# A decoder on eight NeuronCores: the ends of a top-32 attention, value rows moved into it, experts split up, and filler matmuls

## The chip, the cores and the metric

One Trainium2 chip, all 8 cores. Time is the device time in microseconds (us) of the slowest core; lower is better. Cores 0 to 3 (die 0) compute batch 0 and cores 4 to 7 (die 1) batch 1. The four cores of a batch do the same work up to the last three stages, where each takes a quarter of the rows, and they never exchange data: the time is that of the core that happens to be latest.

## The reference, cut to what matters

The reference is a decoder of four layers of attention, context attention and feed-forward on x of (2, 512, 128), everything in float32. The changed parts are these.

```python
# layer 0 attention: causal, 16 heads of 8;  layer 1 attention: 16 heads of 8, relative bias
scores = q @ k.T * 8 ** -0.5 + rel_bias          # (16, 512, 512)
keep   = scores >= 32nd largest of the row       # top 32 of 512 keys
x = x + (softmax(where(keep, scores, -inf)) @ v * head_gates) @ Wo + bo
# layers 1 and 2, context attention on 77 context rows (layer 2: two blocks, 16 heads of 64, rotary q and k)
# layer 2 feed-forward, "bit": rows rounded to 8 bits, weights to -1, 0, 1
h = gelu(bitlinear(x, w1, b1)); x = x + bitlinear(h, w2, b2)
# layer 3 feed-forward, linear experts: per expert e only w_in[e].T @ w_out[e].T is needed
```

## The kernel before

Each stage is a region: a block with one instruction stream for each engine, ordered by semaphores, and all engines meet at its end. The order of the work inside a region is written out by hand.

**normalise** (lines 122 to 233) scales the rows and transposes them. Ahead of its transposes TensorE runs three 128x512 matmuls that compute nothing (line 211).

**stacked_heads** (lines 374 to 458) makes q, k and v of an attention with 8 wide heads, in four groups of 128 columns: per group three 128x512 matmuls (q, k, v), VectorE takes q, ScalarE takes k and v and rounds q and k, VectorE adds the rounding parts (lines 439 and 446). It serves layer 0 and layer 1 ("l1").

**causal_attention** (line 461 on) is layer 0's attention: 64 units (head, 128 rows). Scores come one unit ahead, transposes 5 units behind, and value matmuls in a burst after each 16 units. It isn't edited, but it stands right behind stacked_heads.

**top_attention** (lines 659 to 960) is layer 1's. 64 units u of (group of 4 heads, tile of 128 rows, head), in one software pipeline over steps i. For unit u: TensorE places the relative bias and adds the scores in one of 4 banks (lines 700 and 706), ScalarE copies them (905), VectorE finds the largest 8 (801), GpSimd marks them (876), TensorE subtracts a bar from the bank (712), VectorE finds the next 8 (807), GpSimd and TensorE bar these too (885, 718), VectorE finds 8 more, replaces them and finds the last 8 (813, 814, 820). After each 4 units VectorE works out the smallest value that is kept (`smallest`, lines 827 to 836). LATE = 7 steps behind, ScalarE makes the mask of the keys below it and shifts the scores (`prepare`, lines 921 and 924), TensorE transposes both into one of 2 banks (`turn`, 728 and 731), ScalarE takes the exponential (932), and 4 steps later TensorE multiplies with the values (`values`, 746). Per group of 16 units the sums are divided (`take`, `turn_out`, `divide`); after the last one the rows are transposed (782), multiplied with Wo, each product followed by the output bias as a matmul of one row (787, 788), and added to x (866).

**bit_feed_forward** (lines 2099 to 2316): TensorE runs 16 expert products of the next layer ahead of the transposes of x (`multiply_experts(0)`, line 2746), and 16 more between the two linear layers. GpSimd scales and rounds each of the four tiles of the hidden layer (lines 2268 to 2278, seven operations a tile), TensorE transposes it and multiplies it (2152, 2160), VectorE adds it to x (2211).

**project** and **paired_context_attention** (lines 236 and 1294) make q, k, v of a context attention and run it, over 8 pairs of heads.

## Time and profile before

| | us |
|---|---|
| median of 3 runs (lowest, highest) | 1171.45 (1161.41, 1212.61) |
| the profiled execution's own time | 1177.91 |
| its span on the slowest core (4) | 1176.1 |
| spans of cores 0 to 7 | 1167.3, 1151.6, 1153.7, 1163.8, 1176.1, 1175.4, 1174.9, 1174.6 |
| busy on core 4: TensorE, VectorE, ScalarE, GpSimd | 1006.3, 673.5, 603.0, 471.2 |

The profiled execution takes 1.8 us more than the span of its slowest core. A granted TensorE clock of 1.00 is 2.4 GHz and 0.50 is 1.2 GHz. On core 4 top_attention runs from 182.4 to 454.2 us of the span and bit_feed_forward from 1088.6 to 1114.2.

### The profile page before, as it was taken

What the parts mean: (1) busy time and instruction counts of PE and PEld (TensorE: products, weight loads), DVE (VectorE), ACT (ScalarE), POOL (GpSimd) and SP (SyncE); (2) the same over time, 40 slices, a digit from 0 to 9 for tenths busy, and PEclk for the clock granted to TensorE, in tenths of its full rate; (3) what the DMA queues carried; (4) which work ended last, traced back from release to release, by engine and by line L of the source; (5) the groups of instructions that cost most, each with busy time, mean ns of one, the idle gap of its engine ahead of it and who ended that gap; (6) DMA issues with size and microseconds to landing.
All of it is one profiled execution on the core that took longest, in us unless ns stands there. A gap on an engine that the chain in (4) does not pass through costs nothing. (4 is left out here: it accounts for less than half of the span.)

```text
span 1176.1 us, 15501 instructions; the slowest of 8 cores (1151.6 to 1176.1 us)
## 1 busy us (share of the span) xinstructions
PE 1006.3 (86%) x4961; PEld 551.9 (47%) x4961; DVE 673.5 (57%) x1805; ACT 603.0 (51%) x1278; POOL 471.2 (40%) x469
## 2 busy tenths in 40 slices
PE   6997687888888857889979999988999999898755
PEld 2554352444444434546634445565444445564634
DVE  4674566999999933831266444572653332753445
ACT  3684223788888850443215777134075664152331
POOL 5121005888888812610036444341542332620401
PEclk9599797899999956899989999999887888899665
DMA  2400704000000001600010000020400000004000
GB/s 80 125 1 15 237 0 143 1 1 1 1 1 1 1 1 33 200 1 1 1 53 1 1 1 1 1 72 1 125 1 1 1 1 1 1 1 143 1 1 3
DMA packets 8290, 36.91 MB, mean 31 GB/s; under 512 B 913, under 2 KB 1425, under 8 KB 6802
## 3 DMA queue, kind: packets, MB, share of 16 engines
q1 hardware_dynamic: 8210, 35.93, 10.2%
q8 instruction: 40, 0.66, 0.2%
q14 instruction: 40, 0.33, 0.1%
HBM read 35.86 MB, written 0.07 MB: 31 GB/s over the span
## 5 line engine op out<-in xcount | busy, mean ns | idle before, releaser
L1097 DVE CUSTOM_DVE_ANT_0 w_e<-bank,key_add 128x512 f32<-128x512 f32 x128 | 86.9, 682 | 133.2 <-PE bank L1006 133.1
L1087 POOL TENSOR_SCALAR w_e<-w_e,xn 128x512 f32<-128x512 f32 x128 | 87.5, 695 | 141.4 <-DVE xn L1105 141.1
L195 POOL TENSOR_TENSOR rstd<-spread,minus_half 128x4 f32<-128x4 f32 (+1 forms) x18 | 17.5, 974 | 311.8 <-DVE spread L164 220.6
L876 POOL TENSOR_SCALAR t_first<-t_s,t_best 128x512 bf16<-128x512 f32 x64 | 100.1, 1563 | 50.9 <-PE bank L718 23.6
L885 POOL TENSOR_SCALAR t_second<-t_s,t_best 128x512 bf16<-128x512 f32 x64 | 100.1, 1565 | 0.0
L1133 ACT ACTIVATE w_et<-bank 128x512 f32<-128x512 f32 x128 | 70.3, 594 | 53.4 <-PE bank L1015 53.4
L1123 ACT ACTIVATE w_e<-w_e,xn 128x512 f32<-128x512 f32 x128 | 90.8, 715 | 1.5 <-DVE xn L1097 1.5
L1015 PEld LDWEIGHTS bank<-const_sb,w_e 128*128 128x128 f32 x512 | 59.6, 148 | 53.9 <-issue 29.4
L211 PE MATMUL bank<-const_sb 128*128 128x512 f32 x96 | 58.7, 759 | 30.3 <-DMA const_sb<-in_constants 7.6
L1006 PE MATMUL bank<-arena 64*128 64x512 f32 x256 | 79.2, 701 | 2.9 <-PEq L261 1.9
L1015 PE MATMUL bank<-const_sb,w_e 128*128 128x128 f32 x512 | 75.9, 296 | 0.5 <-ACT w_et L1133 0.4
L700 PE MATMUL bank<-arena,const_sb 128*128 128x512 f32 x128 | 71.2, 640 | 3.1 <-PEq L388 2.9
L310 POOL TENSOR_TENSOR arena<-rope_part,rope_swapped 128x512 f32<-128x512 f32 x48 | 62.2, 1320 | 22.9 <-DVE rope_swapped L333 22.3
L1027 PE MATMUL bank<-w_et,v 128*64 128x512 f32 x224 | 66.1, 671 | 0.0
L231 ACT ACTIVATE xn_t<-bank 128x256 f32<-128x256 f32 (+1 forms) x11 | 4.0, 365 | 101.1 <-PE bank L216 101.1
L295 ACT ACTIVATE v<-bank 128x512 f32<-128x512 f32 (+1 forms) x20 | 11.9, 596 | 83.4 <-PE bank L282 83.4
L1746 PE MATMUL bank<-xn_t,arena 128*128 128x512 f32 (+1 forms) x98 | 49.5, 628 | 3.6 <-ACT hid L1813 1.9
L1761 PEld LDWEIGHTS bank<-arena,hid 128*128 128x128 f32 (+1 forms) x392 | 46.6, 192 | 12.4 <-issue 5.7
L1761 PE MATMUL bank<-arena,hid 128*128 128x128 f32 (+1 forms) x392 | 48.8, 278 | 3.2 <-DVE hid L1860 1.8
L728 PE MATMUL bank<-const_sb,t_s 128*128 128x128 f32 x256 | 42.9, 295 | 8.7 <-ACT t_low L921 7.1
L801 DVE MAX8 t_best<-t_s 128x8 f32<-128x512 f32 x64 | 43.6, 681 | 11.3 <-ACT t_s L905 11.0
L905 ACT ACTIVATE t_s<-bank 128x512 f32<-128x512 f32 x64 | 37.7, 588 | 23.8 <-PE bank L706 23.8
(394 smaller groups left out, 2273.5 us busy)
## 6 DMA issues: line engine op xcount, KB each, us to landing
arena<-in_ffn SPq DMA_DIRECT2D x8, 1024.0 KB, 10.5
arena<-in_relative SPq DMA_DIRECT2D x16, 448.0 KB, 10.8
arena<-in_cross SPq DMA_DIRECT2D x8, 896.0 KB, 12.5
arena<-in_self SPq DMA_DIRECT2D x8, 512.0 KB, 8.2
small_sb<-in_early SPq DMA_DIRECT2D x1, 1945.5 KB, 14.1
arena<-in_ffn SPq DMA_DIRECT2D x4, 409.0 KB, 6.6
small_sb<-in_late SPq DMA_DIRECT2D x1, 1504.5 KB, 7.6
arena<-in_first SPq DMA_DIRECT2D x1, 1030.0 KB, 9.6
```

Source lines behind the costliest of these rows:

```text
L310: nc.gpsimd.tensor_tensor(dst, rope[2][:, n % RING, :nd], rope[3][:, n % RING, :nd], ALU.add).then_inc(sig["rope_done"].sem, sig["rope_don ...
L700: nc.tensor.matmul(s_bank[u % NS][:], flip, bias(4 * g + j, qt), start=True, stop=False)
L876: nc.gpsimd.tensor_scalar(first_mask[:, u % 2, :], s_sb[:, u % NW, :], best[:, u % NL, 7:8], None, ALU.is_ge).then_inc(sig["first_masked"] ...
L885: nc.gpsimd.tensor_scalar(second_mask[:, u % 2, :], s_sb[:, u % NW, :], best[:, u % NL, 15:16], None, ALU.is_ge).then_inc(sig["second_mask ...
L1006: nc.tensor.matmul(s_bank[(u + h) % NS][:], q[rows(h), p, qt * P:(qt + 1) * P], k[rows(h), p, :], start=True, stop=True).then_inc(sig["s_d ...
L1015: ins = nc.tensor.transpose(t_bank[u % NT2][:, c * P:(c + 1) * P], e_sb[:, u % NE, c * P:(c + 1) * P], ident)
L1027: ins = nc.tensor.matmul(o_bank[rows(h), :], v[:, c, at:at + 64], e_t[:, (2 * p + h) % NTS, c, :], start=c == 0, stop=c == TB - 1)
L1087: nc.gpsimd.tensor_scalar(e, e, rden[:, u:u + 1], 1.0, ALU.mult, ALU.mult).then_inc(sig["norm_rows"].sem, sig["norm_rows"].step())
L1097: nc.vector.tensor_tensor_reduce(out=e_sb[:, u % NE, :], in0=s_bank[u % NS][:], in1=key_add, scale=-scale, scalar=3.0e38, op0=ALU.add, op1 ...
L1123: nc.scalar.activation(e, e, ACT.Exp, bias=least[:, u:u + 1], scale=-1.0, accum_out=den[:, u:u + 1]).then_inc(sig["exp_done"].sem, sig["ex ...
L1133: nc.scalar.activation(e_t[:, (2 * p + h) % NTS, :, qt * P:(qt + 1) * P], t_bank[u % NT2][:].rearrange("p (k q) -> p k q", q=P), ACT.Copy) ...
L1761: ins = nc.tensor.matmul(out, hid[:m, r % 2, c, t * P:(t + 1) * P], down(c), start=c == 0, stop=c == nch - 1 and row is None)
```

## The change

- **keep_busy** is new: n matmuls of 128x512 that compute nothing. Three end stacked_heads (both layers), one stands in each of the first 2 or 3 steps of paired_context_attention, 2 or 4 end `project` ahead of it, three stand in steps 4 to 6 of top_attention and two in its last two steps.
- **Value rows.** For layer 1, v is no longer made in stacked_heads, but in steps 0 to 3 of top_attention, in banks that are not in use yet.
- **The last four units** of top_attention (60 to 63) are masked and shifted by VectorE (`last_rows`), no longer by ScalarE. Their transposes leave the loop and alternate with the value matmuls of the batch before.
- **The last row tile** gets banks of its own and is divided, turned, multiplied and added apart from the other three; the output bias is placed in the banks ahead of the products, behind unit 61's transposes.
- **Experts.** bit_feed_forward makes 2 expert products ahead of the transposes (not 4), 4 between the layers, and one behind each of the first two hidden transposes; both results have banks of their own. VectorE rounds hidden tiles 2 and 3, and the output steps are computed by VectorE in three operations for all tiles (`widths`) instead of by GpSimd in two per tile.

```diff
+def keep_busy(core, n, bank):
+
+    for _ in range(n):
+        core.nc.tensor.matmul(bank[:], core.ident, core.warm, start=True, stop=True)
 
...
+def project(core, jobs, rope=None, prefetch=None, zeros=(), spread=None, idle=0):
+                i += 1
+            for _ in range(idle):
+                if i >= NB:
+                    wait_taken(pe, i - NB)
+                keep_busy(core, 1, core.bank[i % NB])
                 i += 1
...
+    KINDS = 2 if v is None else 3
-            for n in range(3 * GROUPS):
-                g, which = divmod(n, 3)
+            for n in range(KINDS * GROUPS):
+                g, which = divmod(n, KINDS)
+            keep_busy(core, 3, core.bank[RING])
-                act.wait_ge(sig["mm_done"].sem, sig["mm_done"].at(3 * g + 3))
-                nc.scalar.activation(v[:, g, :], core.bank[(3 * g + 2) % RING][:], ACT.Copy).then_inc(
-                    sig["v_taken"].sem, sig["v_taken"].step())
+                if v is not None:
+                    act.wait_ge(sig["mm_done"].sem, sig["mm_done"].at(KINDS * g + 3))
+                    nc.scalar.activation(v[:, g, :], core.bank[(KINDS * g + 2) % RING][:], ACT.Copy).then_inc(
+                        sig["v_taken"].sem, sig["v_taken"].step())
 
...
+    LAST = BATCH * (NB - 1)
+    STEPS = U + 3
+    o_last, y_last, y_rows = s_bank[1], s_bank[2], s_bank[0]
+    v_bank = (t_bank[0], t_bank[1], o_bank, y_bank)
+
+    GROUPS = H // 4
+
+    pieces = [(g, BATCH * (g + 1), range(TB)) for g in range(GROUPS - 1)]
+    pieces += [(GROUPS - 1, NB - 1, range(TB - 1)), (GROUPS - 1, NB, range(TB - 1, TB))]
+    out_at = {LATE + 4 + 16 * (g + 1) + 1: g for g in range(GROUPS - 1)}
...
+                if u < LAST:
+                    pe.wait_ge(sig["low_masked"].sem, sig["low_masked"].at(u + 1))
+                    pe.wait_ge(sig["shifted"].sem, sig["shifted"].at(u + 1))
+                else:
+                    pe.wait_ge(sig["masked"].sem, sig["masked"].at(u - LAST + 1))
+                    pe.wait_ge(sig["kept"].sem, sig["kept"].at(u - LAST + 1))
+                if u == 0:
+                    pe.wait_ge(sig["v_taken"].sem, sig["v_taken"].at(TB))
                 if u >= 2:
...
+                o = o_last[:, 0:P] if b == NB - 1 else o_bank[:, qt * P:(qt + 1) * P]
...
+            def value_rows(c):
+
+                nc.tensor.matmul(v_bank[c][:], v_from[0][:, c * P:(c + 1) * P], v_from[1], start=True,
+                                 stop=True).then_inc(sig["mm_done"].sem, sig["mm_done"].step())
+
+            def place_output_bias():
+
+                for qt in range(TB):
+                    y = y_last[:, 0:C] if qt == TB - 1 else y_rows[:, qt * C:(qt + 1) * C]
+                    nc.tensor.matmul(y, core.ones_row[0:1, :], bo, start=qt in (0, TB - 1), stop=False)
+
+            def turn_rows(n):
+
+                tiles = pieces[n][2]
+                pe.wait_ge(sig["sum_turned"].sem, sig["sum_turned"].at(n + 1))
+                for qt in tiles:
+                    ins = nc.tensor.transpose(s_bank[3][:, qt * P:(qt + 1) * P], o_q[:, qt, :], ident)
+                ins.then_inc(sig["raw_ready"].sem, sig["raw_ready"].step())
+
+            def output(n, done):
+
+                tiles = pieces[n][2]
+                pe.wait_ge(sig["act_done"].sem, sig["act_done"].at(done))
+                for qt in tiles:
+                    y = y_last[:, 0:C] if qt == TB - 1 else y_rows[:, qt * C:(qt + 1) * C]
+                    ins = nc.tensor.matmul(y, o_t[:, qt * P:(qt + 1) * P], wo, start=False, stop=qt >= TB - 2)
+                ins.then_inc(sig["y_done"].sem, sig["y_done"].step())
 
             place_bias(0)
...
+                if i < TB:
+                    value_rows(i)
+                elif i < LATE:
+                    keep_busy(core, 1, y_bank)
                 if 0 <= i - LATE < U:
                     turn(i - LATE)
-                g, late = divmod(i - LATE - 4 - 16, 16)
-                if late == 1 and 0 <= g < H // 4 - 1:
-                    turn_out(g)
-            turn_out(H // 4 - 1)
-
-            pe.wait_ge(sig["sum_turned"].sem, sig["sum_turned"].at(H // 4))
-            for qt in range(TB):
-                ins = nc.tensor.transpose(o_bank[:, qt * P:(qt + 1) * P], o_q[:, qt, :], ident)
-            ins.then_inc(sig["raw_ready"].sem, sig["raw_ready"].step())
-            pe.wait_ge(sig["act_done"].sem, sig["act_done"].at(1))
-            for qt in range(TB):
-                y = s_bank[0][:, qt * C:(qt + 1) * C]
-                nc.tensor.matmul(y, o_t[:, qt * P:(qt + 1) * P], wo, start=True, stop=False)
-                ins = nc.tensor.matmul(y, core.ones_row[0:1, :], bo, start=False, stop=True)
-            ins.then_inc(sig["y_done"].sem, sig["y_done"].step())
+                if i == U + 1:
+                    pe.wait_ge(sig["counted"].sem, sig["counted"].at(U - 3))
+                if i > U:
+                    keep_busy(core, 1, s_bank[0])
+                if i in out_at:
+                    turn_out(out_at[i])
+            for c in range(TB):
+                turn(LAST + c)
+                if c == 1:
+                    place_output_bias()
+                values(NB - 2, c)
+            for c in range(TB):
+                values(NB - 1, c)
+                if c == 1:
+                    turn_out(GROUPS - 1)
+            turn_rows(GROUPS - 1)
+            output(GROUPS - 1, 1)
+            turn_out(GROUPS)
+            turn_rows(GROUPS)
+            output(GROUPS, 2)
...
+            def last_rows(u):
+
+                s = s_sb[:, u % NW, :]
+                dve.wait_ge(sig["least_done"].sem, sig["least_done"].at(NB))
+                dve.wait_ge(sig["turn_done"].sem, sig["turn_done"].at(u - 1))
+                nc.vector.tensor_scalar(low_mask[:, u % 2, :], s, least[:, u % NL:u % NL + 1], None,
+                                        ALU.is_lt).then_inc(sig["masked"].sem, sig["masked"].step())
+                dve.wait_ge(sig["masked"].sem, sig["masked"].at(u - LAST + 1))
+                nc.vector.tensor_scalar(s, s, best[:, u % NL, 0:1], -1.0, ALU.subtract, ALU.mult).then_inc(
+                    sig["kept"].sem, sig["kept"].step())
...
+                if i - 1 in out_at:
+                    divide(out_at[i - 1])
+            for u in range(LAST, U):
+                last_rows(u)
+            divide(GROUPS - 1)
+            divide(GROUPS)
+
+            rows = dst[:].rearrange("p t c -> p (t c)")
             dve.wait_ge(sig["y_done"].sem, sig["y_done"].at(1))
-            rows = dst[:].rearrange("p t c -> p (t c)")
-            nc.vector.tensor_tensor(rows, rows, s_bank[0][:], ALU.add)
+            nc.vector.tensor_tensor(rows[:, 0:3 * C], rows[:, 0:3 * C], y_rows[:, 0:3 * C], ALU.add)
+            dve.wait_ge(sig["y_done"].sem, sig["y_done"].at(2))
+            nc.vector.tensor_tensor(rows[:, 3 * C:], rows[:, 3 * C:], y_last[:, 0:C], ALU.add)
...
-                if i == 0:
+                if i == TB + 1:
+                    pool.wait_ge(sig["v_taken"].sem, sig["v_taken"].at(TB))
                     nc.gpsimd.memset(v[:].rearrange("p c (h w) -> p c h w", w=32)[:, :, :, 8], 1.0).then_inc(
                         sig["aux_pool"].sem, sig["aux_pool"].step())
...
+            def take_values(c):
+
+                act.wait_ge(sig["mm_done"].sem, sig["mm_done"].at(c + 1))
+                nc.scalar.activation(v[:, c, :], v_bank[c][:], ACT.Copy).then_inc(
+                    sig["v_taken"].sem, sig["v_taken"].step())
+
+            def take(n):
+
+                _, batches, tiles = pieces[n]
+                cols = slice(tiles[0] * P, (tiles[-1] + 1) * P)
+                act.wait_ge(sig["pv_done"].sem, sig["pv_done"].at(batches))
+                if n >= 1:
+                    act.wait_ge(sig["out_done"].sem, sig["out_done"].at(n))
+                src = o_last[:, 0:P] if n == GROUPS else o_bank[:, cols]
+                nc.scalar.activation(o_sb[:, cols], src, ACT.Copy).then_inc(sig["o_done"].sem, sig["o_done"].step())
+
+            def take_rows(n, done):
+
+                cols = slice(pieces[n][2][0] * P, (pieces[n][2][-1] + 1) * P)
+                act.wait_ge(sig["raw_ready"].sem, sig["raw_ready"].at(done))
+                nc.scalar.activation(o_t[:, cols], s_bank[3][:, cols], ACT.Identity, bias=v_bias).then_inc(
+                    sig["act_done"].sem, sig["act_done"].step())
...
+                if i < TB:
+                    take_values(i)
+                if i + 1 in out_at:
+                    take(out_at[i + 1])
+            for u in range(LAST - 1, U):
+                exps(u)
+            take(GROUPS - 1)
+            take_rows(GROUPS - 1, 1)
+            take(GROUPS)
+            take_rows(GROUPS, 2)
...
+                if 0 <= i < LAG:
+                    keep_busy(core, 1, y_bank)
...
+            def multiply_expert(e):
+
+                ins = experts[0](e, expert_bank[e // 4][:, e % 4 * C:(e % 4 + 1) * C])
+                if e % 4 == 3:
+                    ins.then_inc(sig["experts_done"].sem, sig["experts_done"].step())
 
...
+                if t in rounded_by_pool:
+                    pe.wait_ge(sig["prod_done"].sem, sig["prod_done"].at(t + 1))
+                else:
+                    pe.wait_ge(sig["rounded"].sem, sig["rounded"].at(t - 1))
...
-            multiply_experts(0)
+            multiply_expert(0)
+            multiply_expert(1)
...
-            multiply_experts(1)
+            for e in range(2, 6):
+                multiply_expert(e)
             for t in range(NT + 1):
                 if t < NT:
                     turn_hidden(t)
+                if t < 2:
+                    multiply_expert(6 + t)
                 if t >= 1:
                     second(t - 1)
...
+            def round_hidden(t):
+
+                dve.wait_ge(sig["scaled"].sem, sig["scaled"].at(t + 1))
+                nc.vector.tensor_scalar(hid[:, t, :], hid[:, t, :], scale2[:, t:t + 1], ROUND, ALU.mult, ALU.add).then_inc(
+                    sig["rounded"].sem, sig["rounded"].step())
+
+            def widths():
+
+                dve.wait_ge(sig["scaled"].sem, sig["scaled"].at(NT))
+                link(dve, nc.vector.tensor_tensor(step2[:], size2[:], core.rstd[:], ALU.mult))
+                link(dve, nc.vector.tensor_scalar(step2[:], step2[:], 1e-5, 1.0 / 127.0, ALU.max, ALU.mult))
+                link(dve, nc.vector.tensor_scalar(step2[:], step2[:], wmean[:, 1:2], None, ALU.mult))
+
             def finish(t):
 
-                dve.wait_ge(sig["stacked"].sem, sig["stacked"].at(t + 1))
...
-                link(pool, nc.gpsimd.tensor_scalar(scale2[:, at], inverse2[:, at], 127.0, limit2[:, at], ALU.mult,
-                                                   ALU.min))
-                nc.gpsimd.tensor_scalar(hid[:, t, :], hid[:, t, :], scale2[:, at], ROUND, ALU.mult, ALU.add).then_inc(
-                    sig["prod_done"].sem, sig["prod_done"].step())
-                link(pool, nc.gpsimd.tensor_scalar(step2[:, at], size2[:, at], core.rstd[:, at], 1e-5, ALU.mult,
-                                                   ALU.max))
-                nc.gpsimd.tensor_scalar(step2[:, at], step2[:, at], wmean[:, 1:2], 1.0 / 127.0, ALU.mult,
-                                        ALU.mult).then_inc(sig["stacked"].sem, sig["stacked"].step())
+                nc.gpsimd.tensor_scalar(scale2[:, at], inverse2[:, at], 127.0, limit2[:, at], ALU.mult,
+                                        ALU.min).then_inc(sig["scaled"].sem, sig["scaled"].step())
+                if t in rounded_by_pool:
+                    pool.wait_ge(sig["scaled"].sem, sig["scaled"].at(t + 1))
+                    nc.gpsimd.tensor_scalar(hid[:, t, :], hid[:, t, :], scale2[:, at], ROUND, ALU.mult, ALU.add).then_inc(
+                        sig["prod_done"].sem, sig["prod_done"].step())
...
+                if t in (0, 2):
+                    take_experts(t // 2)
...
-                        zeros=[v[64:P]], spread=(0, keys[:], wide(k[:], H, 1), wide(w["mask8"], KC, 2)))
+                        zeros=[v[64:P]], spread=(0, keys[:], wide(k[:], H, 1), wide(w["mask8"], KC, 2)), idle=2)
...
-                                                         wide(wide(w["mask64"], 8, 1), KC, 3)))
+                                                         wide(wide(w["mask64"], 8, 1), KC, 3)), idle=4)
```

## Rows read from the trace of the kernel before

**Rows 1.** The page: its header, and the granted clock in 40 slices of 29.4 us.

```profile
span 1176.1 us, 15501 instructions; the slowest of 8 cores (1151.6 to 1176.1 us)
...
PEclk9599797899999956899989999999887888899665
```

**Rows 2.** Spans and mean granted clock of the cores: core 0.

```profile
core 0: 1167.3 us, clock 0.888
```

**Rows 3.** Core 4, two stretches: length, then busy PE, PEld, DVE, ACT, POOL, clock.

```profile
30.00:57.00 27.00, 27.00 (x95) 14.11 (x96) 17.07 (x53) 18.73 (x60) 5.19 (x12) 0.51 0.46 134
417.00:460.00 43.00, 30.13 (x169) 18.95 (x170) 8.76 (x29) 15.13 (x26) 2.23 (x3) 0.50 0.00 0
```

**Rows 4.** Core 0's stretch of layer 0; then layer 1's v matmuls on cores 0 and 4.

```profile
28.00:67.00 39.00, 39.00 (x149) 19.66 (x149) 22.66 (x70) 25.12 (x80) 6.00 (x14) 0.50 0.29 94
...
L400 PE MATMUL bank<-xn_t,small_sb x16: 592/592/668, 174.0 to 183.0; 128*128 128x512 f32 x16
...
L400 PE MATMUL bank<-xn_t,small_sb x16: 592/592/667, 169.0 to 178.1; 128*128 128x512 f32 x16
```

**Rows 5.** Core 4 in order of time: layer 1's stacked_heads, first and last.

```profile
170.12 0.75 DVE L439 TENSOR_SCALAR q_whole<-bank,small_sb 128x512 f32<-128x512 f32 x1 [0.85 <-PE bank L400]
...
180.70 0.75 DVE L446 SCALAR_TENSOR_TENSOR q<-q_high,const_sb,q_whole 128x512 fp32r<-128x512 f32 x1 [0.79 <-ACT q_high L419]
181.37 0.74 DVE L446 SCALAR_TENSOR_TENSOR k<-k_high,const_sb,k_whole 128x512 fp32r<-128x512 f32 x1
...
182.43 1.10 PE L700 MATMUL bank<-arena,const_sb 128*128 128x512 f32 x2 [2.92 <-PEq L388]
```

**Rows 6.** Core 4 in order of time: first steps of top_attention.

```profile
185.50 1.58 POOL L876 TENSOR_SCALAR t_first<-t_s,t_best 128x512 bf16<-128x512 f32 x1 [17.85 <-DVE t_best L801]
...
202.84 1.56 POOL L876 TENSOR_SCALAR t_first<-t_s,t_best 128x512 bf16<-128x512 f32 x1
...
217.52 0.69 DVE L801 MAX8 t_best<-t_s 128x8 f32<-128x512 f32 x1 [0.96 <-ACT t_s L905]
```

**Rows 7.** Core 4 in order of time: the end of top_attention.

```profile
421.03 1.09 PE L728 MATMUL bank<-const_sb,t_s 128*128 128x128 f32 x4 [1.08 <-ACT t_low L921]
...
423.05 0.26 DVE L836 TENSOR_REDUCE t_least<-t_fit 128x4 f32<-128x100 f32 x1
...
437.50 0.71 ACT L921 ACTIVATE t_low<-t_s,t_least 128x512 bf16<-128x512 f32 x1
...
441.27 1.93 PE L746 MATMUL bank<-t_et,v 128*32 128x128 f32 x32 [0.69 <-ACT t_et L932]
...
453.49 0.69 DVE L866 TENSOR_TENSOR x_sb<-x_sb,bank 128x512 f32<-128x512 f32 x1 [7.84 <-PE bank L788]
```

**Rows 8.** Core 4: normalise's three fillers in layer 1, ahead of and behind its attention.

```profile
164.16 2.81 PE L211 MATMUL bank<-const_sb 128*128 128x512 f32 x6 [1.64 <-PEq L1735]
...
454.48 5.46 PE L211 MATMUL bank<-const_sb 128*128 128x512 f32 x6 [1.03 <-PEq L687]
```

**Rows 9.** Core 4: an operation of VectorE on 128x512 in SBUF.

```profile
1074.74 0.43 DVE L2094 TENSOR_SCALAR w2q<-wtmp 128x512 bf16<-128x512 f32 x1
```

**Rows 10.** Core 4 in order of time: bit_feed_forward.

```profile
1090.69 6.03 PE L2746 MATMUL bank<-arena 128*128 128x128 f32 x32
...
1092.54 0.83 POOL L2262 TENSOR_SCALAR xn<-xn,scale 128x128 f32<-128x128 f32 x2 [0.99 <-DVE scale L2231]
...
1107.66 0.70 POOL L2274 TENSOR_SCALAR bhid<-bhid,scale 128x512 f32<-128x512 f32 x1
...
1110.45 0.70 POOL L2274 TENSOR_SCALAR bhid<-bhid,scale 128x512 f32<-128x512 f32 x1
```

**Rows 11.** Core 4: first VectorE operation of layer 2's two context attentions.

```profile
770.95 0.86 DVE L1410 TENSOR_REDUCE p_mx<-bank 128x4 f32<-128x308 f32 x2 [3.76 <-PE bank L1338]
...
1023.48 0.86 DVE L1410 TENSOR_REDUCE p_mx<-bank 128x4 f32<-128x308 f32 x2 [4.87 <-PE bank L1338]
```

**Rows 12.** Core 4: first TensorE operation of layer 1's context attention.

```profile
464.74 3.56 PE L1338 MATMUL bank<-keys,q 128*128 128x154 f32 x24 [1.16 <-PEq L261]
```

102 lines of the change are left out of this document (41 added, 61 removed).

## The prediction

> **What bounds the kernel now.** I read the page first, for where the clock is low, because most of the diff is TensorE work that computes nothing. The slices at 5 to 7 are slice 2, slices 5 and 7, slices 15 and 16 (that is 412 to 470 us) and the last three [rows 1]. I then read the spans of the cores, the granted clock of single stretches, and the order of time at the places that the diff touches.
>
> No engine bounds the whole span. In the middle of top_attention VectorE does (it is busy nearly all of the time), and nothing there is changed. The ends are different. From 417 to 460 us VectorE works 8.8 us of 43, ScalarE 15.1, GpSimd 2.2 and TensorE 30.1 at half clock [rows 3]: this is a chain in which each engine waits for the one before it. The start of layer 0's attention is a second such place: from 30 to 57 us TensorE's row is full, but at half clock [rows 3], on core 0 from 28 to 67 [rows 4].
>
> Which core counts: core 4 is last in this execution, but slices 29 to 34 stand at 8 tenths [rows 1] on its die alone, a stretch at a clock between the two levels that no part of the change touches. Without it the last core is core 0 with 1167.3 [rows 2], or 1169.1 with the 1.8 us that lie around a span. This is 2 us under the median of the runs (1171.45), so I make the sum on 1169.1 and take the terms from core 4's rows, which have the same work.
>
> **The change part by part.**
>
> *Value rows out of stacked_heads.* Before, from the first q (170.12) to the end of the last addition (181.37 + 0.74 = 182.11) it takes 12.0 us [rows 5]. TensorE sets this pace with three matmuls of 0.86 a group. With two, VectorE does: four takes and eight additions at a spacing of 0.67 (180.70 to 181.37 [rows 5]) are 8.1 us, and about 1.2 us of waits for the first two banks remain. So 9.3 in place of 12.0: **-2.7**. The three fillers that follow are 2.8 us at full clock [rows 8]; TensorE has then done its eight matmuls at about 176, so they end near 179, under VectorE's end at 179.4. They cost nothing. In layer 0, with three kinds, TensorE is free about 2.5 us before the region ends (the idle time ahead of the next matmul was 2.92 in layer 1 [rows 5]), so they just fit: 0, at worst +0.4.
>
> *Start of top_attention.* The 2.92 us of idleness [rows 5] come just before a fall of the clock. Five steps then take 17.3 us (first marks at 185.50 and 202.84 [rows 6]). GpSimd alone would need nine of its 1.56 us operations between these two, 14.0 us: -3.3. Later VectorE waits again, 0.96 us [rows 6], in a second dip behind step 6: with the fillers of steps 4 to 6 ahead of it, -1.4. Against this the four value matmuls (0.86 each at full clock) raise TensorE's step to about 3.1 us, as much as GpSimd's two marks; I allow +1.0 for the four steps. Sum **-3.7**. ScalarE's four extra copies stand where it idles. GpSimd's fill of ones moves behind a wait for them; behind it stand the marks of step 6, and the copies are over two steps earlier: 0. Bounds: -4.7, and +14 if the clock is low anyway (the slow rival below).
>
> *Tail of top_attention.* Before, the smallest kept values are known at 423.3, but ScalarE begins the mask of unit 63 at 437.50, because its mask and shift (1.43 us), TensorE's transposes, and ScalarE's exponential follow each other, 3.6 us a unit; the last values start at 441.27, and the addition ends at 454.2 [rows 7]. After, VectorE masks and shifts in 2 x 0.43 us [rows 9] plus the wait between them, so 1.0 a unit, ahead of TensorE. TensorE is then the bound. From 421.03 on it has a transpose group (1.6 with its second half), a filler (5.46 / 3 = 1.8 [rows 8]), values 0.65, the next group, the next filler: no gap until past 427. If the clock comes back there, what is left is four groups of 0.9, eight batches of values of 0.42, the bias 1.4, a wait for the last exponential 0.8 and the turn of the three row tiles 0.6, to about 437.4. Divide, turn, take, product and the same again for the last tile, whose first steps run beside the others, add about 4.6: the end is near 442 in place of 454.2, **-12.2**. If the clock stays low, the same list is 1.6 a group, 2.9 for the bias and 1.8 for the filler, and ends near 451: -3.3. I take the first end, since there is no gap left in the list. The change of normalise's fillers hangs on it too: 5.46 us at low clock, 2.81 at full [rows 8]; 0.5 of the difference is hidden behind VectorE's statistics: **-2.1**, or 0. If VectorE's masks had no cover they would cost 1.0 for one unit, the first: it needs the smallest values, and TensorE is busy with the filler at that time.
>
> *bit_feed_forward.* 16 expert products took 6.03 us from 1090.69; the rows that TensorE needs next were ready at 1093.4 [rows 10]. Half of them end at 1093.7: **-2.9**. GpSimd then paces the hidden tiles, 2.79 us apart (1107.66 to 1110.45 [rows 10]), in seven operations. For tiles 2 and 3 the rounding and the two step operations leave it, which is about half: 2 x 1.4 less, and VectorE's rounding (0.43 and a wait) comes back once on the path: **-2.3**. The two expert products behind the first transposes are 0.9 each at full clock and lie in gaps of TensorE of over 1 us. Bounds -6 and -2.
>
> *Fillers ahead of the context attentions.* In layer 2 they stand behind TensorE's last projection, where it waits for GpSimd: 3.76 and 4.87 us until VectorE's first operation [rows 11]. The second began at low clock; with four fillers (3.4 us) in the gap the clock stays: **-1.1** for the second, 0 for the first. In layer 1 the gap is only 1.16 us [rows 12], and two fillers are 1.9: **+0.8**. The ones inside paired_context_attention lie ahead of a wait for VectorE: 0.
>
> *Layer 0's attention.* Its clock fell just behind the gap that the three fillers now fill. If it no longer falls, there is gain on every core, and most on the last one. Core 0 was low for 39 us and core 4 for 27 [rows 3, 4], and core 0 came to layer 1 5.0 us later (174.0 against 169.0 [rows 4]): about 0.43 us lost for each us at low clock, some 17 on core 0. The other end is 0: the first steps have only scores, small ones, and the fillers do nothing for them. I take 0 on the latest of eight cores, because one core that falls is enough.
>
> Sum: -2.7 - 3.7 - 12.2 - 2.1 - 5.2 - 1.1 + 0.8 = -26.2, so 1169.1 - 26.2 = **1143**.
>
> **The rivals.** (a) *Layer 0 is cured as well*, on all eight cores: 1143 - 17 = **1126**. For it: once the clock had come back, it stayed through steps of the same kind. Against it: the start has less to do per step, and all cores must hold.
>
> (b) *The tail stays at half clock.* 12.2 becomes 3.3 and the 2.1 go: 1143 + 11 = **1154**. For it: from 30 to 57 us TensorE's row was full and the clock stayed at 0.51 [rows 3], so a full row isn't enough. The work there was scores and transposes, and the tail is mostly transposes. The Trainium skill (TensorE: Matmul & The Clock Gate, Part 4: PE-mode transpose) says that transposes don't count as TensorE being busy, as matmuls do; by that rule only the fillers and values of the tail would count, and this rival would come about. The full row at low clock agrees with it; no run here has tried it.
>
> (c) *Fillers queue in front of the work.* This ends slower. Place: steps 0 to 7 and on of top_attention. If the clock falls there all the same, a value row or a filler costs 1.8 us [rows 8], and TensorE's step grows from about 3.7 to 5.4 us against the 3.12 of GpSimd; behind step 7 the transposes and values at half clock keep it near 5.6. Each low step then costs about 2.4 us, and from 11 low steps on the whole gain is gone. Twenty of them give 1143 + 4 + 48 = **1195**. Against it: denser TensorE work raised the clock before, and the steps in the middle ran at full clock.
>
> (d) *The new order doesn't shorten the ends*: the regions' ends wait for the fillers, VectorE's new waits hold up the last list, and only stacked_heads and half of bit_feed_forward remain, 6 us: **1163**.
>
> **How the numbers follow.** Forecast 0.32, (a) 0.30, (b) 0.25, (c) 0.04, (d) 0.09. What a measurement of this kernel can tell from no change is about 2%, 23 us, so the border of faster is 1148. Faster: the forecast, less a little of its scatter, and (a), 0.62 with the edge of (b); within 2%: the rest of the forecast, (b) and (d), 0.34; slower: 0.04. The range goes from below (a), for some more gain of its own bounds, to (d): 1120 to 1163; outside lie (c) and the edges of (a) and (d).
>
> **What would show it.** In the changed kernel's trace: stacked_heads of layer 1 from first q to last addition 9.3 us; clock 1.00 in the first 30 us of top_attention; first marks of units 0 and 5 14 to 15 us apart; from the smallest values to the end of the addition under 20 us (30.9 before), with the clock back within 6 us; fillers of the next normalise 2.8 us; hidden tiles 2 and 3 1.4 us apart. The clock between 30 and 57 us tells (a) from the forecast, the clock of the tail tells (b). I am wrong if the last core is decided by something else: a new low stretch in a stage that isn't edited, or another stretch like slices 29 to 34.

## The result and the profile after

The changed kernel takes **1132.24 us** (median of 4 runs, 1130.67 to 1134.62), the kernel before in the same comparison 1161.41 and 1171.45; the ratio is 0.9709, 95% interval 0.9629 to 0.9788: faster by 2 to 4%. Runs in which one die was held at a lower clock than the other are left out of the total times, ratios and medians below. Forecast were 1143 and 1120 to 1163. The profiled execution took 1134.62; its slowest core is core 1. The page's header and its row of granted clocks, in slices of 28.3 us:

```profile
span 1132.8 us, 15617 instructions; the slowest of 8 cores (1118.5 to 1132.8 us)
...
PEclk9578699999999998899989999999999999999765
```

Against [rows 1], whose slices are 29.4 us long, slices 15 and 16 stand at 9 and 8 in place of 5 and 6. Slice 2, the start of layer 0's attention, is as low as before. Two groups of windows of core 1 (length, busy PE, PEld, DVE, ACT, POOL, clock, DMA): layer 0's attention and the end of top_attention, against [rows 3].

```profile
28.00:55.00 27.00, 26.94 (x96) 13.91 (x96) 17.91 (x55) 19.50 (x64) 5.15 (x12) 0.55 0.47 137
55.00:67.00 12.00, 12.00 (x57) 5.90 (x58) 5.13 (x17) 6.29 (x19) 0.86 (x2) 0.50 0.00 0
419.00:431.00 12.00, 9.79 (x57) 5.51 (x56) 7.89 (x20) 7.75 (x14) 2.08 (x2) 0.57 0.01 1
431.00:443.00 12.00, 9.83 (x121) 6.88 (x119) 3.69 (x11) 3.89 (x8) 0.00 (x0) 1.00 0.00 1
443.00:447.00 4.00, 3.54 (x5) 1.59 (x6) 2.48 (x13) 0.00 (x0) 1.86 (x2) 0.60 0.01 2
```

The order of time on core 1 at the places of the prediction. stacked_heads of layer 1 and the start of top_attention [rows 5, 6]:

```profile
177.57 0.75 DVE L454 TENSOR_SCALAR q_whole<-bank,small_sb 128x512 f32<-128x512 f32 x1 [0.84 <-PE bank L413]
...
186.30 0.75 DVE L461 SCALAR_TENSOR_TENSOR k<-k_high,const_sb,k_whole 128x512 fp32r<-128x512 f32 x1
...
190.43 3.11 POOL L962 TENSOR_SCALAR t_first<-t_s,t_best 128x512 bf16<-128x512 f32 x2 [16.19 <-DVE t_best L870]
...
204.22 1.12 PE L724 MATMUL bank<-arena,const_sb 128*128 128x512 f32 x2 [1.05 <-ACT t_unread L998]
...
207.29 1.56 POOL L962 TENSOR_SCALAR t_first<-t_s,t_best 128x512 bf16<-128x512 f32 x1 [0.90 <-PE bank L742]
```

From first q to last addition it is 187.05 - 177.57 = 9.5 us (12.0 before). The row at 190.43 holds the first marks of units 0 and 1, the one at 207.29 that of unit 5: 16.9 us, where it was 17.3, although the clock is now 1.00. The end of top_attention and the next normalise [rows 7, 8]:

```profile
426.80 0.26 DVE L905 TENSOR_REDUCE t_least<-t_fit 128x4 f32<-128x100 f32 x1
...
427.10 0.49 DVE L924 TENSOR_SCALAR t_low<-t_s,t_least 128x512 bf16<-128x512 f32 x1
...
428.63 1.12 PE L758 MATMUL bank<-const_sb,t_s 128*128 128x128 f32 x4
...
430.96 0.60 PE L758 MATMUL bank<-const_sb,t_s 128*128 128x128 f32 x4
...
437.05 0.65 PE L777 MATMUL bank<-t_et,v 128*32 128x128 f32 x16 [0.33 <-ACT t_et L1019]
...
442.87 0.29 DVE L952 TENSOR_TENSOR x_sb<-x_sb,bank 128x128 f32<-128x128 f32 x1 [0.91 <-PE bank L817]
...
443.46 4.51 PE L218 MATMUL bank<-const_sb 128*128 128x512 f32 x6 [0.63 <-PEq L711]
```

From the smallest kept values (427.06) to the end (443.16) it is 16.1 us, where it was 30.9. The same four transposes take 1.12 us at 428.63 and 0.60 at 430.96: the clock is back at most 3.9 us behind the smallest values. It is lost again in the next normalise (4.51 us for fillers that take 2.81 at full clock). And bit_feed_forward [rows 10]:

```profile
1052.25 2.04 PE L2277 MATMUL bank<-rows_sb 1*128 1x128 f32 x8 [1.17 <-PEq L2849]
...
1054.22 3.78 PE L2874 MATMUL bank<-arena 128*128 128x128 f32 x16
...
1057.80 0.79 PE L2248 MATMUL bank<-const_sb,xn 128*128 128x128 f32 x4
...
1064.04 0.66 PE L2262 MATMUL bank<-const_sb,bhid 128*128 128x128 f32 x4 [0.43 <-POOL bhid L2406]
...
1067.93 0.66 PE L2262 MATMUL bank<-const_sb,bhid 128*128 128x128 f32 x4
...
1069.20 0.66 PE L2262 MATMUL bank<-const_sb,bhid 128*128 128x128 f32 x4 [0.39 <-DVE bhid L2324]
...
1071.07 0.35 DVE L2337 SCALAR_TENSOR_TENSOR x_sb<-bank,step,x_sb 128x128 f32<-128x128 f32 x1 [0.48 <-PE bank L2270]
```

The same steps in the kernel before (core 4), which [rows 10] don't hold:

```profile
1088.72 2.04 PE L2167 MATMUL bank<-rows_sb 1*128 1x128 f32 x8 [1.18 <-PEq L2720]
...
1096.56 0.60 PE L2141 MATMUL bank<-const_sb,xn 128*128 128x128 f32 x4
...
1102.82 0.66 PE L2152 MATMUL bank<-const_sb,bhid 128*128 128x128 f32 x4 [0.44 <-POOL bhid L2274]
...
1111.20 1.11 PE L2152 MATMUL bank<-const_sb,bhid 128*128 128x128 f32 x4 [1.25 <-POOL bhid L2274]
...
1113.81 0.35 DVE L2211 SCALAR_TENSOR_TENSOR x_sb<-bank,step,x_sb 128x128 f32<-128x128 f32 x1 [0.61 <-PE bank L2160]
```

TensorE begins to transpose the rows of x 5.55 us behind the start of the bias (7.84 before), and the transposes of hidden tiles 2 and 3 are 1.27 us apart. The 16 matmuls at L2874 are 8 of the program, two expert products; each is recorded twice.

Because one core decides the time, and dips of the clock (stretches at 0.50) fall differently on each, I read stages on all eight cores: mean, and the largest in brackets. Each runs from the start of one instruction to the start of another: layer 0 from its first q matmul to layer 1's; stacked_heads to the first bias matmul of top_attention; "main" to unit 63's; "tail" to the last addition; the way to layer 1's context scores; the middle up to layer 2's first context scores; layer 2 to its last ones; the way to bit_feed_forward; that function to its last addition.

| us | before | after | without any new filler | without context fillers |
|---|---|---|---|---|
| layer 0 | 157.9 (166.9) | 156.5 (162.8) | 160.0 (166.9) | 155.2 (158.3) |
| stacked_heads | 13.5 | 11.0 | 10.9 | 10.9 |
| main | 227.7 (232.0) | 226.9 (231.3) | 228.2 (228.7) | 225.0 (228.7) |
| tail | 45.0 (45.3) | 30.2 (30.9) | 32.1 (34.4) | 30.0 (30.7) |
| to layer 1's context | 10.4 | 10.6 | 9.5 | 10.2 |
| middle | 304.5 | 304.3 | 305.5 | 305.7 |
| layer 2 (before: cores 0 to 3; cores 4 to 7 ran at 0.81 there) | 248.1 (251.6) | 247.7 (249.3) | 250.9 (252.1) | 250.5 (251.8) |
| to bit_feed_forward | 46.5 (48.2) | 46.2 (47.6) | 47.2 (47.8) | 47.8 (47.9) |
| bit_feed_forward | 25.0 | 18.9 | 19.0 | 18.9 |

### The profile page after: what moved, and what is told of

It is laid out like the page before. It is cut to its first block and busy times, and to the rows that moved or that the text cites. A ratio compares the mean times of both kernels' runs of the same rounds, so it can differ in the third digit from the quotient of the medians.

```text
span 1132.8 us, 15617 instructions; the slowest of 8 cores (1118.5 to 1132.8 us)
## 1 busy us (share of the span) xinstructions
PE 990.0 (87%) x5019; PEld 541.2 (48%) x5019; DVE 679.0 (60%) x1821; ACT 596.2 (53%) x1272; POOL 466.9 (41%) x459
## 5 line engine op out<-in xcount | busy, mean ns | idle before, releaser
L1120 PEld LDWEIGHTS bank<-const_sb,w_e 128*128 128x128 f32 x512 | 54.8, 140 | 48.9 <-POOL w_e L1192 39.4
L1111 PE MATMUL bank<-arena 64*128 64x512 f32 x256 | 71.7, 639 | 3.2 <-PEq L268 1.9
L1120 PE MATMUL bank<-const_sb,w_e 128*128 128x128 f32 x512 | 69.9, 279 | 1.1 <-ACT w_et L1238 0.8
L724 PE MATMUL bank<-arena,const_sb 128*128 128x512 f32 x128 | 67.4, 609 | 2.9 <-ACT t_unread L998 1.6
L1132 PE MATMUL bank<-w_et,v 128*64 128x512 f32 x224 | 60.4, 618 | 0.0
L1868 PEld LDWEIGHTS bank<-arena,hid 128*128 128x128 f32 (+1 forms) x392 | 46.5, 192 | 12.4 <-issue 5.7
L1945 DVE SCALAR_TENSOR_TENSOR x_sb<-bank,gates,x_sb 128x128 f32<-128x128 f32 x64 | 18.0, 343 | 50.5 <-PE bank L1868 50.5
L1019 ACT ACTIVATE t_et<-bank 128x512 f32<-128x512 f32 x64 | 38.2, 597 | 17.4 <-PE bank L761 15.5
## 6 DMA issues: line engine op xcount, KB each, us to landing
arena<-in_ffn SPq DMA_DIRECT2D x8, 1024.0 KB, 10.4
```

Source lines behind the costliest of these rows:

```text
L724: nc.tensor.matmul(s_bank[u % NS][:], flip, bias(4 * g + j, qt), start=True, stop=False)
L1111: nc.tensor.matmul(s_bank[(u + h) % NS][:], q[rows(h), p, qt * P:(qt + 1) * P], k[rows(h), p, :], start=True, stop=True).then_inc(sig["s_d ...
L1120: ins = nc.tensor.transpose(t_bank[u % NT2][:, c * P:(c + 1) * P], e_sb[:, u % NE, c * P:(c + 1) * P], ident)
L1132: ins = nc.tensor.matmul(o_bank[rows(h), :], v[:, c, at:at + 64], e_t[:, (2 * p + h) % NTS, c, :], start=c == 0, stop=c == TB - 1)
L1868: ins = nc.tensor.matmul(out, hid[:m, r % 2, c, t * P:(t + 1) * P], down(c), start=c == 0, stop=c == nch - 1 and row is None)
```

## The experiments

Times are medians, or single runs where there are only two. The changed kernel lies at 1132.2 in the first comparison and at 1135.2 in the last group. Ratios are to the kernel before, run beside each group. Stage times are those of one profile for each kernel.

**All new fillers off.**

```diff
 def keep_busy(core, n, bank):
-    for _ in range(n):
-        core.nc.tensor.matmul(bank[:], core.ident, core.warm, start=True, stop=True)
+    return
```

> The changed kernel without any of the new filler matmuls (the four to six that compute nothing in stacked_heads, in steps 4 to 6 of top_attention, in its last two steps, and ahead of and inside the context attentions); the reordering of the work stays. Theory A, the fillers are what brings TensorE's clock back in the tail: the clock from 420 to 440 us stays at half, the stretch from the last bias matmul to the end of the addition goes from 30.4 back to about 39 to 42 us (45.1 in the kernel before), and the kernel takes 10 to 15 us more than the changed one. Rival B, the new order alone fills TensorE enough: the stretch stays at 30 to 33 us and the time is within 4 us of the changed kernel's. For the start of top_attention: by A its first six steps show the half clock again and unit 6's first marks come at 22 us or more after unit 0's (20.1 with fillers); by B under 20, because three fillers no longer stand in the loop.

1144.1 us, ratio 0.9744 (0.9725 to 0.9763). The ratio lies within the changed kernel's interval (0.9629 to 0.9788), because the kernel before was slower in this group as well (1174.8), so the totals alone don't part the two. The stages do: their means add up to 11 us more than the changed kernel's. The fillers are worth some 9 to 12 us, but hardly in the tail: that is 32.1 us in the mean, not 39 to 42. Rival B holds there; windows of its core 1:

```profile
420.00:433.00 13.00, 9.97 (x73) 7.46 (x69) 7.59 (x19) 5.97 (x11) 0.00 (x0) 0.55 0.01 1
433.00:443.00 10.00, 8.22 (x79) 5.36 (x79) 1.33 (x5) 2.80 (x6) 0.00 (x0) 0.74 0.00 0
443.00:450.00 7.00, 5.35 (x16) 2.34 (x17) 3.31 (x15) 0.71 (x2) 2.41 (x3) 1.00 0.00 1
```

With transposes, values and biases alone the clock comes back too, on all eight cores, but on most of them some microseconds later. At the start, A holds: on core 0 the clock is at half from 185 to 195 us, and unit 6's first largest values come 22.3 us after unit 0's on all cores (20.1 on five cores of the changed kernel, 21.5 or 21.6 on three).

**Only the two fillers of the tail off.**

```diff
-                if i > U:
-                    keep_busy(core, 1, s_bank[0])
```

> The changed kernel without the two fillers in the last steps of top_attention; all else stays. If these two bring the clock back: half clock to the end of the stretch, which takes 37 to 42 us in place of 30.4, and the next normalise's fillers 5.4 us. If the closer order of transposes and values is enough: the clock comes back at most 2 us later and the stretch takes 29 to 31 us, since two fillers less also free up to 3.6 us of TensorE at half clock.

Two runs, 1133.6 and 1139.3. Tail 31.4 us (29.8 to 33.4), between the two theories: the clock comes back on all cores, on most of them later. These fillers are worth 1.2 us against the changed kernel's profile; the other kernels with this tail have means of 29.8 to 30.9, so little more than the scatter.

**ScalarE masks the last four units again.**

```diff
-                if u < LAST:
+                if u < U:
                     pe.wait_ge(sig["low_masked"].sem, sig["low_masked"].at(u + 1))
...
-            for u in range(LAST, U):
-                last_rows(u)
...
-            for u in range(LAST - 1, U):
-                exps(u)
+            for u in range(LAST, U):
+                exps(u - 1)
+                prepare(u)
+            exps(U - 1)
```

> The changed kernel with the last four units masked and shifted by ScalarE again, as before (1.43 us a unit in the chain with its exponential), the last row tile apart and the early output bias kept. My theory: VectorE's masks are the main part of the tail's gain, so three units of the chain come back at 2.2 to 3.6 us a unit: the stretch from the last bias matmul to the end of the addition goes from 30.4 to 36 to 40 us. Rival: TensorE bounds the tail either way and the gain came from the split of the last tile and the early bias: 30 to 33 us.

1142.7 us. Tail 39.4 (37.6 to 40.6): 9.2 of the 14.8 us are VectorE's masks. (In this profile cores 2 and 3 ran at 0.81 from 172 to 331 and from 602 to 762 us; their tails, between these, are 39.2, like the others'.) Its core 0 shows that they act by the clock as well: windows, and two of ScalarE's masks.

```profile
419.00:425.00 6.00, 3.10 (x32) 1.81 (x26) 0.00 (x0) 3.96 (x7) 0.00 (x0) 1.00 0.01 3
425.00:443.00 18.00, 14.64 (x104) 10.16 (x104) 1.32 (x5) 6.07 (x12) 0.00 (x0) 0.51 0.00 1
```

```profile
427.01 0.71 ACT L1006 ACTIVATE t_low<-t_s,t_least 128x512 bf16<-128x512 f32 x1
...
431.07 0.71 ACT L1006 ACTIVATE t_low<-t_s,t_least 128x512 bf16<-128x512 f32 x1
```

From 419 to 425 us the clock was full and TensorE had work for half of the time; from 425 on the clock was at half (0.51), and a unit takes 4.06 us. How much of the 9.2 us is the longer chain and how much the clock is not parted by this run.

**Small fillers in the first 16 steps of layer 0's attention.**

```diff
+                if 0 <= i < 16:
+                    nc.tensor.matmul(y_bank[:, :256], core.ident, core.warm[:, :256], start=True, stop=True)
                 if LAG <= i < U + LAG:
                     turn(i - LAG)
```

> The changed kernel with a small extra filler (256 columns, 0.43 us at full clock) in each of the first 16 steps of causal_attention in layer 0, where the clock falls at 30 us in every core and stays at half for 27 to 37 us. If the low stretch starts because TensorE has too little ahead of it and in these steps: the clock stays at full or comes back some 10 us after 30, layer 0 takes 145 to 150 us from its first to layer 1's first projection in place of 153 to 163, and the kernel 5 to 12 us less. Rival: the clock falls all the same (a full TensorE row before has not prevented it), each filler then costs 0.9 us in a loop which TensorE bounds, and layer 0 takes 8 to 14 us more.

1131.7 us, ratio 0.9637 (0.9618 to 0.9656). The clock is 1.00 from 28 to 67 us on all eight cores; core 2's windows, and then the changed kernel's core 2:

```profile
28.00:55.00 27.00, 27.00 (x146) 15.76 (x146) 18.63 (x59) 20.11 (x67) 5.15 (x12) 1.00 0.48 138
55.00:67.00 12.00, 12.00 (x85) 7.28 (x82) 9.66 (x32) 10.75 (x36) 2.59 (x6) 1.00 0.01 1
```

```profile
28.00:55.00 27.00, 26.93 (x102) 13.92 (x105) 17.95 (x57) 19.48 (x64) 5.14 (x12) 0.57 0.42 136
55.00:67.00 12.00, 12.00 (x86) 6.88 (x78) 8.54 (x27) 10.12 (x36) 2.05 (x5) 0.97 0.00 1
```

TensorE's row is full in both; what differs is what fills it. But the stage gains less than the first theory said (145 to 150): 153.2 us in the mean (156.5), 155.0 at most (162.8). On core 2 some 23 us less at half clock (27 us at 0.57 in the mean: 27 x 0.43 x 2) make 3.6 us (154.4 to 150.8); the fillers take room as well. The kernel gained nothing that can be told from the changed one (its ratio lies within that one's interval): in the profile its last core was one with a stretch at 0.81 in top_attention (231.8 us for "main").

**No fillers at the end of stacked_heads.**

```diff
-            keep_busy(core, 3, core.bank[RING])
```

> The changed kernel without the three fillers at the end of stacked_heads, in layer 0 and in layer 1; those in top_attention stay. In layer 1: if the start of top_attention needs a full TensorE ahead of it, the clock is at half for its first 10 us, unit 1's first marks come 2.7 us after unit 0's in place of 1.5 and unit 6's at 22 in place of 20.1. If the fillers of steps 4 to 6 and the value rows do it: 1.5 to 1.8 and 20 to 21. In layer 0: if its three fillers shorten the low stretch that begins at 30 us in every core, the stage from first q to layer 1's first q is longer again (mean of eight cores near 160 us and the latest core 165 or more, as in the kernel before and in the kernel without fillers, against a mean of 156.5 in the changed one); if they do nothing there, the mean stays at 155 to 158.

1141.6 us, ratio 0.982 (0.9749 to 0.9891). Layer 1: the first theory. The clock is 0.55 from 179 to 190 us on its core 4, unit 1 comes at 2.7 us, unit 6 at 22.3 to 23.6. "Main" is 229.4 us in the mean, 2.5 more than in the changed kernel; on the six cores that don't stand at 0.81 there it is 228.1. Layer 0: mean 157.0, latest 164.9, between the two. Over all profiles it is clearer: the three kernels without these fillers (before, this one, no filler at all) have means of 157.9, 157.0 and 160.0 and a latest core at 164.9 to 166.9; the nine profiles with them and an unedited attention have means of 154.7 to 157.0 and a latest core at 157.2 to 162.8. By these means the stage is 2.4 us shorter with them, though the clock falls all the same. The size is uncertain: this kernel and the one without any filler have the same code in layer 0 and lie 3.0 us apart.

**Value rows in stacked_heads again.**

```diff
-                                      None if name == "l1" else v,
+                                      v,
...
-                if i < TB:
-                    value_rows(i)
-                elif i < LATE:
+                if TB <= i < LATE:
                     keep_busy(core, 1, y_bank)
...
-                if i < TB:
-                    take_values(i)
```

> The changed kernel with the value rows multiplied in stacked_heads again; the fillers stay where they are, steps 0 to 3 of top_attention have neither value rows nor fillers. stacked_heads should take 2.5 us more (13.4 in place of 10.9). Theory A, the value rows stand in the chain of the first steps (second bar, ScalarE's count, bias, scores, first bar) and cost their full 1.0 us each: unit 6's first marks come at 16 to 17 us after unit 0's in place of 20.1, and the move of the value rows was worth nothing or lost 1 us. Rival B, they fill gaps of TensorE and keep its clock up: unit 6 at 20 us or more, at half clock, and the move was worth 2.5 to 5 us.

1138.3 and 1139.0 us. stacked_heads 13.5, as expected; unit 6 at 19.0 us on four cores (clock 0.91 from 185 to 205 us), 20.7 to 21.8 on the four with a longer dip (0.66 to 0.74). Neither theory: on the four better cores the value rows cost the start 1.0 us altogether, not 1.0 each. Without them GpSimd's marks are waited for; rows of this kernel's core 0 show TensorE waiting for two of them, and GpSimd itself waiting once, for ScalarE's copy of unit 2's scores.

```profile
193.98 1.56 POOL L958 TENSOR_SCALAR t_first<-t_s,t_best 128x512 bf16<-128x512 f32 x1 [1.51 <-ACT t_s L987]
...
195.60 0.39 PE L736 MATMUL bank<-t_first,barred 128*128 128x512 bf16 x1 [1.07 <-POOL t_first L958]
...
197.13 0.39 PE L742 MATMUL bank<-t_second,barred 128*128 128x512 bf16 x1 [1.15 <-POOL t_second L967]
```

So the move is worth 2.5 - 1.0 = 1.5 us on those cores, and 1.9 by the means ("main" is 226.3 in place of 226.9). It also left fewer dips at the start: here the clock from 185 to 205 us is under 1.00 on all eight cores, in the changed kernel on three, two of them at 0.81.

**Value rows and fillers where TensorE waits for ScalarE's count.**

```diff
                     bar_second(i - 2)
+                if i < TB:
+                    value_rows(i)
+                elif i < LATE:
+                    keep_busy(core, 1, v_bank[i - TB])
                 if i + 1 < U:
                     place_bias(i + 1)
...
-                if i < TB:
-                    value_rows(i)
-                elif i < LATE:
-                    keep_busy(core, 1, y_bank)
```

> The changed kernel with the value rows and the fillers of steps 4 to 6 placed behind the second bars and ahead of the next bias, where TensorE waits 0.6 to 1.0 us for ScalarE's count, in place of behind the first bars. If the start is a chain through TensorE, each of seven steps becomes shorter by its wait, 0.6 to 1.0 us: unit 6's first marks at 15 to 17 us after unit 0's in place of 20.1, and the kernel 3 to 5 us less. If GpSimd's two marks a step (3.1 us) or the clock set the pace: unit 6 at 19 to 22 us and no change.

1130.6 us, ratio 0.9723 (0.9653 to 0.9794): not to be told from the changed kernel. Unit 6 at 20.1 us on every core: no step became shorter. TensorE's wait only moved; it now waits for GpSimd's second marks, and GpSimd for the bar that follows them. Two rows of core 1:

```profile
192.98 0.39 PE L742 MATMUL bank<-t_second,barred 128*128 128x512 bf16 x1 [0.50 <-POOL t_second L971]
...
193.68 1.56 POOL L962 TENSOR_SCALAR t_first<-t_s,t_best 128x512 bf16<-128x512 f32 x1 [0.75 <-PE bank L742]
```

What the edit did was to make the cores alike: "main" is 224.4 to 225.6 us on all eight, where the changed kernel has 224.6 to 231.3.

**No fillers at the context attentions.**

```diff
-                if 0 <= i < LAG:
-                    keep_busy(core, 1, y_bank)
...
-                        zeros=[v[64:P]], spread=(0, keys[:], wide(k[:], H, 1), wide(w["mask8"], KC, 2)), idle=2)
+                        zeros=[v[64:P]], spread=(0, keys[:], wide(k[:], H, 1), wide(w["mask8"], KC, 2)))
...
-                                                         wide(wide(w["mask64"], 8, 1), KC, 3)), idle=4)
+                                                         wide(wide(w["mask64"], 8, 1), KC, 3)))
```

> The changed kernel without the fillers ahead of and inside the context attentions. If they do what I took (1.1 us gained in the second attention, 0.8 lost in layer 1): the stretch from the first to the second attention's scores in layer 2 takes 247 to 250 us in place of 246.2 to 249.2, and the way from top_attention's end to layer 1's context attention 0.8 us less (9.7 in place of 10.4 to 11.5). If they hold the clock through the attention's start, as the kernel without any filler suggests: that stretch takes 249 to 252 us in all cores, 3 us more. If they do nothing: no stage differs by over 0.5 us.

1141.5 us, ratio 0.9857 (0.9758 to 0.9956). Layer 2 takes 250.5 in place of 247.7 us, the way to bit_feed_forward 47.8 in place of 46.2, the middle 305.7 in place of 304.3: the second theory, on seven of eight cores (core 2 takes 247.5 in layer 2). Windows of its core 0, then of the changed kernel's core 1, at the start of layer 2's two attentions and at the end of the second one's scores:

```profile
753.00:763.00 10.00, 7.88 (x36) 7.27 (x37) 7.01 (x18) 2.00 (x3) 3.43 (x3) 0.73 0.61 210
...
980.00:990.00 10.00, 5.78 (x29) 5.39 (x30) 5.40 (x14) 1.37 (x2) 4.98 (x5) 0.83 0.00 0
1003.00:1013.00 10.00, 10.00 (x58) 7.56 (x58) 5.01 (x11) 4.56 (x9) 2.03 (x3) 0.83 0.00 0
```

```profile
756.00:766.00 10.00, 9.45 (x43) 5.85 (x42) 6.18 (x15) 1.77 (x3) 5.76 (x5) 1.00 0.55 196
981.00:991.00 10.00, 9.17 (x41) 5.54 (x40) 6.18 (x15) 1.79 (x3) 5.76 (x5) 1.00 0.01 2
1003.00:1013.00 10.00, 10.00 (x67) 7.29 (x68) 5.68 (x13) 4.99 (x10) 3.23 (x3) 1.00 0.01 2
```

Against the changed kernel these fillers are worth 5 to 6 us, the 0.4 that they cost ahead of layer 1's context included. Against the kernel before it is less. From layer 1's context to bit_feed_forward that kernel has the same code as this one and no fillers either, yet the three stages add up to 600.5 us on its cores 0 to 3 (596.9 to 606.1), to 603.9 here and to 598.2 in the changed kernel. So 2 us of gain are seen against the kernel before; why it dips less than this one isn't shown.

**GpSimd rounds all hidden tiles.**

```diff
-    by_dve, rounded_by_pool = (0, 1), (0, 1)
+    by_dve, rounded_by_pool = (0, 1), (0, 1, 2, 3)
```

> The changed kernel with GpSimd rounding all four hidden tiles again (as in the kernel before), the expert products split as changed and the step operations left on VectorE. bit_feed_forward took 25.0 us from its bias matmuls to the last addition before and 18.9 after. By my sum (experts 2.9, hidden tiles 2.3) the rounding's share comes back and no more: two tiles at GpSimd's rounding with its wait, 0.7 to 1.4 each, so 20 to 21.5 us. Rival: the expert products that stood ahead of the hidden tiles were all of it: 18.9 to 19.5. Rival: GpSimd's queue was all of it: 22 us or more.

bit_feed_forward 19.9 us on all cores: the rounding is 1.0 of 6.0 us, a little less than I took; both rivals fall. (One run, 1131.4.)

**The last group in one piece.**

```diff
-    pieces = [(g, BATCH * (g + 1), range(TB)) for g in range(GROUPS - 1)]
-    pieces += [(GROUPS - 1, NB - 1, range(TB - 1)), (GROUPS - 1, NB, range(TB - 1, TB))]
+    pieces = [(g, BATCH * (g + 1), range(TB)) for g in range(GROUPS)]
...
-            turn_out(GROUPS)
-            turn_rows(GROUPS)
-            output(GROUPS, 2)
```

> The changed kernel with the last group of four heads turned, divided and multiplied in one piece of four row tiles, as before, in place of three tiles and one; VectorE's masks and the early bias stay. The kernel with ScalarE's masks lost 9.2 us of the tail's 14.8, the one without the tail's fillers 1.2. If the split of the last tile is worth the remaining 4 us or so, the stretch from the last bias matmul to the end of the addition takes 33 to 35 us in place of 30.2. If the last tile's own chain (turn, divide, turn, take, product, add, 4 us behind the first piece) costs as much as it saves: 29 to 31 us, and the rest belongs to the early bias and the clock.

Tail 30.0 us (30.2): the split is worth nothing; the second theory. 1135.4 and 1136.7 us. If the parts add up (the masks and the fillers both act on the clock, so they need not), the tail's are 9.2 (masks), 1.2 (fillers), 0 (split), and 4.4 for the early bias and the alternating transposes, which were not tried apart.

**Both additions**: the edits of the fourth and the seventh experiment together.

```diff
+                if 0 <= i < 16:
+                    nc.tensor.matmul(y_bank[:, :256], core.ident, core.warm[:, :256], start=True, stop=True)
...
                     bar_second(i - 2)
+                if i < TB:
+                    value_rows(i)
+                elif i < LATE:
+                    keep_busy(core, 1, v_bank[i - TB])
...
-                if i < TB:
-                    value_rows(i)
-                elif i < LATE:
-                    keep_busy(core, 1, y_bank)
```

> The changed kernel with the small fillers in the first 16 steps of layer 0's attention and with the value rows placed behind the second bars. If the two act apart from each other: layer 0's stage 153.2 in the mean and 155 at most (156.5 and 162.8), top_attention 224.6 in all cores whose clock isn't held at 0.81 (226.9 in the mean), the slowest core 4 to 8 us under the changed kernel's: 1124 to 1129 us. Rival: the slowest of eight cores is set by dips behind top_attention and by the stretches at 0.81, and nothing is left of it: 1130 to 1134.

**The changed kernel again**, same chip.

> The changed kernel itself, beside the last three on the same chip: 1130 to 1135 us, the latest core again the one with the longest low stretch in layer 0 or a stretch at 0.81.

With both: 1128.1 us (five runs, 1124.0 to 1129.2), ratio 0.9695 (0.9660 to 0.9729). The changed kernel: 1135.2 (three runs), 0.9749 (0.9685 to 0.9814). The intervals overlap, so the total doesn't part them. The stages do: layer 0 151.5 (153.9) against 155.8 (157.2), main 225.0 (226.0) against 227.1 (231.2); behind it the middle and layer 2 take 305.2 and 247.7 against 304.6 and 247.3. The mean core is 3.2 us faster and the slowest 6.8 (means of those runs). It is the fastest version I have. In this profile of the changed kernel the last core was core 0, with 231.2 us for "main", five dips in it and no stretch at 0.81; its layer 0 was no longer than that of three others. So the second half of that expectation missed.

## Why the prediction came out as it did

The forecast of "faster" and its range held; the time is 11 us under 1143. It lies nearer rival (a)'s 1126, but not by (a)'s mechanism. The sum was made for core 0 of the kernel before. The table sets it against core 1, the last one after (spans 1167.3 and 1132.8, 34.5 apart), and against the means of all cores (for layer 2 before, of cores 0 to 3):

| term | predicted | core 0 before to core 1 after | means |
|---|---|---|---|
| stacked_heads | -2.7 | -2.5 | -2.5 |
| start of top_attention ("main") | -3.7 | -7.2 | -0.8 |
| tail | -12.2 | -14.4 | -14.8 |
| normalise and context fillers of layer 1 | -2.1 + 0.8 | +0.7 | 0.0 |
| layer 2 and the way behind it | -1.1 | -5.5 - 1.6 | -0.6 |
| bit_feed_forward | -5.2 | -5.9 | -6.0 |
| layer 0's attention | 0 | +1.8 | -1.3 |

In the means the terms add up to -26.1, where -26.2 was forecast. That is luck in part: the start gave 2.9 us less than its term, layer 1's normalise and fillers 1.3 less and layer 2 0.5 less, and the tail gave 2.6 more, bit_feed_forward 0.8 and layer 0 1.3. The other 8 us between the two last cores come mostly from dips: core 0 before lay 4.4 us over the mean in "main" and 3.6 in layer 2. Nor was the base of the sum, 1169.1, a fixed number, since it came from one profile: in the last group of runs the kernel before has a median of 1162.5 us beside the changed kernel's 1135.2, 27 us.

- **stacked_heads**: right, 9.5 us where 9.3 were forecast.
- **Start of top_attention**: the saving was put too high, because waits were left out. The clock did stay at 1.00 on core 1, but five steps still took 16.9 us, not 14 to 15. The sum let GpSimd alone set the pace (nine operations, 14.0 us) and added 1.0 for the value matmuls. Without the value rows five steps take 15.8 us on core 0, with 3.4 us at half clock in them: so the value rows cost 1.1, about as allowed, and the other 1.8 are waits of GpSimd that the sum had at nothing, 1.51 of them for ScalarE's copy of unit 2's scores. The waits in the changed kernel (TensorE's of 1.05 us for the count, GpSimd's of 0.90 for the bar, rows above) show a loop through several engines; moving TensorE's extra work to another place in it gained nothing, and no run took the fillers of steps 4 to 6 out alone. The 7.2 us are chance for the most part: core 0's "main" was 232.0 where the mean was 227.7; the mean moved by 0.8.
- **Tail**: right in mechanism. VectorE's masks, the clock back within 4 us (forecast 6), 16.1 us from the smallest values (forecast 18.7). Wrong was the weight of the two fillers: 1.2 us. Rival (b) is rejected: the tail came back to full clock, even without any filler. The rule behind it is not refuted thereby, as the values and the bias stand among the transposes, and half of each group that turns a unit (the mask's part, line 761 of the changed kernel) is an ordinary matmul. In layer 0, where transposes, scores and the causal mask's small matmuls filled TensorE's row, the clock stayed at 0.50. On core 2 it came back during the first value matmuls: 8 of 384 columns take 1.43 us at 54.42 and 8 of 128 columns 0.42 at 57.91, where core 1 takes 0.66 for the latter at 61.23 and is at full clock only from 68 us on. With one matmul of 256 columns in each step it never fell. Rows of core 2:

```profile
54.42 1.43 PE L555 MATMUL bank<-arena,v 128*32 128x384 f32 x8
...
57.91 0.42 PE L555 MATMUL bank<-arena,v 128*32 128x128 f32 x8
```

  The Trainium skill (TensorE: Matmul & The Clock Gate, Part 4: PE-mode transpose) says that transposes don't count as TensorE being busy in the way that matmuls do. The trace fits that on seven cores, where the clock came back between 55 and 58 us, with the first value matmuls; it doesn't prove it, as scores and mask matmuls stood in the low stretch too, and core 1 had the same value matmuls and stayed at half clock up to 68 us.
- **Normalise behind it**: missed. The clock that had come back fell again at 443 us on core 1, and between 431 and 444 us on six others; the fillers took 4.51 us, and the way to the context became no shorter (10.6 us in the mean, 10.4 before). On core 3, whose clock held, it was 9.7.
- **Context fillers**: what they do was mis-sized. I took 1.1 us from one gap of 4.87 us ahead of VectorE's first operation. They hold the clock through the first 10 us of both attentions (and one dip at the end of the second one's scores) and shorten the layers behind by 5 to 6 us against the same kernel without them. Against the kernel before that shows only on the core with the longest dips (251.6 us for layer 2 on core 0, 246.5 to 247.2 on 1 to 3), and the term itself came out at -0.6 in the means.
- **bit_feed_forward**: right in sum, its parts shifted. To the transposes of x 5.55 against 7.84 us: -2.3 (forecast -2.9; TensorE is still 0.9 us late, as its 8 matmuls, two expert products, ran at half clock, 3.78 us). From the first hidden transposes to the last addition 7.0 against 11.0 us: -4.0 (forecast -2.3). Only 1.0 of this is the rounding. The other 3.0 are the step operations off GpSimd, the expert products moved, and the clock (before, the last hidden transposes ran at half of it, 1.11 us, now 0.66); these were not tried apart.
- **Layer 0**: taken at 0. The clock falls at 30 us on all eight cores, so (a) did not happen; yet the stage is 1.3 us shorter in the mean, and by all profiles together some 2.4 us shorter with the three fillers than without. And (a)'s price was wrong: 0.43 us for each us at low clock came from two cores of one profile; taking the low stretch away gave 3.6 us for 23 on core 2, 0.16 each, and 7.9 us (162.9 to 155.0) for some 37 on core 1, 0.21 each, both net of the fillers that did it.
- **Rivals (c) and (d)**: no stage became slower by more than 0.2 us in the mean, and the end of layer 1's stacked_heads doesn't wait for its fillers (11.0 us with them, 10.9 without).

## What to carry to other kernels

Where each engine waits for the one before it, give one link to an idle engine. In this tail that was worth 9.2 us, by a shorter chain and by a TensorE full enough to hold its clock, which were not parted; the two fillers there were worth 1.2. Put a filler into a gap whose wait ends later anyway, and ask of each gap what runs behind it: what it saves is the clock of the work behind, over 10 us and more at the context attentions, not time in the gap. Add up the waits of the engine that is to set the pace, not only its operations: at the start of top_attention they were 1.8 us of 15.8. The time of the slowest of eight cores is a maximum over dips; read stages on all cores, and in more than one profile, before a difference is given to an edit.

## What the hardware showed

Fp32 transposes, 32-row scores and the causal mask's 128x128 bf16 matmuls (11.5, 9.9 and 4.5 us, partly at the same time, of the 20 from 31 us on, on core 2) filled TensorE's row in layer 0 and left the granted clock at 0.50; one more matmul of 128x256 in each step kept it at 1.00 over the same kind of work, on all eight cores.

In the changed kernel's profile cores 4 and 5 stood at 0.81 from 175 to 330 us, cores 6 and 7 of the same die at 1.00 and 0.99 in the same window; their "main" took 231.3 and 228.5 us, that of cores 6 and 7 224.6 and 224.8. In five other profiles of this kernel and its variants two neighbouring cores (0 and 1, 2 and 3, or 4 and 5) stood at 0.81 over nearly the same time, alone of their die. Rows of cores 4 and 6:

```profile
175.00:330.00 155.00, 139.40 (x712) 67.44 (x724) 139.74 (x295) 115.61 (x228) 123.72 (x81) 0.81 0.09 28
```

```profile
175.00:330.00 155.00, 128.92 (x764) 61.85 (x762) 143.60 (x305) 121.52 (x237) 129.69 (x85) 1.00 0.07 28
```

The Trainium skill (TensorE: Matmul & The Clock Gate, Seeing it yourself) describes a peak-current limit that takes a whole die to 13/16 of the clock; the level agrees with 0.81, the extent doesn't: here it was two of a die's four cores.
